# One attention program per pair of sequences in place of three, with row maxima computed beside the exponentials

## The diff under test

The three programs become one. The row maxima are cut into four quarters (a sequence and half of its heads), of 16 units with two heads each. Quarter 0 is computed ahead of the exponentials, each later quarter beside the exponentials of the one before it. A unit is two matmuls of 64 rows each, one from the upper and one from the lower 64 rows of `q_T` and `k_T`, into two banks, and one VectorE reduction over both banks. The scores for the exponentials are also matmuls of 64 rows, and their exponentials are taken one bank at a time from a ring of three banks. `k_T` has half its size and no zeros. The context is copied out by ScalarE instead of VectorE. GpSimd splits three of the four query and key tiles instead of two, and fills the constants of the slots during the second normalization. The diff, without the code that it removes and that is printed above, and without unchanged helpers:

```diff
         @block.gpsimd
         def _(g):
-            for k in range(4):
+            def raised(k):
                 z = st[:, 1 + k // 2, half(k % 2)]
                 g.wait_ge(pow_in, k + 1)
                 g.tensor_tensor(z, z, t.mhalf[:, 0:HALF], ALU.pow).then_inc(pow_out, 1)
+
+            def blanked(slots, s):
+                e = slots[:, s, :, :].rearrange("p g (k d) -> p g k d", d=AD)
+                g.memset(e[:, :, 5:8:2, :], 0.0).then_inc(blank, 1)
+
+            blanked(t.kx, 0)
+            blanked(t.kx, 1)
+            blanked(t.qs, 0)
+            raised(0)
+            blanked(t.qs, 1)
+            g.wait_ge(blank, 2)
+            for s in range(2):
+                g.memset(t.kx[:, s, :, MAX_AT:MAX_AT + 3], 1.0).then_inc(blank, 1)
+            raised(1)
+            g.memset(t.va[:, :, :, :, AD:32], 1.0).then_inc(blank, 1)
+            raised(2)
+            raised(3)
 
...
         @block.scalar
         def _(a):
-            for k in range(2):
-                rows = slice(64 * k, 64 * k + 64)
-                a.activation(t.kT[rows, :, 1 - k:AH:2, :].rearrange("p s h i -> p (s h) i"),
-                             bc(t.ones[rows, 0:1].unsqueeze(2), 64, AH, L), ACT.Copy, scale=0.0).then_inc(k_zero, 1)
...
+def attention(nc, t):
...
     x = p.sb("qk_f32", [128, 2, 2, TQ * HID])
     re = p.sb("qk_rest", [128, 2, TQ * HID])
-    bank = [p.ps(f"att_ps{b}", [128, 512]) for b in range(6)]
-    tb = [p.ps(f"tr_ps{b}", [128, 8, 128], BF16) for b in range(2)]
-    (init, qkv_ps, x_ok, va_ok, hi_ok, slots_ok, tr_ps, tr_ok, odd_ok, vch, gch) = (p.sem(n) for n in (
-        "slots_init", "qkv_ps", "x_ok", "va_ok", "hi_ok", "slots_ok", "tr_ps", "tr_ok", "odd_ok", "vch_s", "pool_chain_s"))
-    largest = RowMaximum(p, t, 0, bank[0:3], tb)
-    side = [(s, w) for s in range(2) for w in range(2)]
-    eights = lambda s, w: (t.qs, kx)[w][:, s, :, :].rearrange("p g (k d) -> p g k d", d=AD)
+    mx = p.sb("row_max", [128, 2, TQ, AH])
+    mr = p.sb("max_rest", [128, TQ, AH // 2])
+    PR = 3
+    pt = p.sb("probs", [128, PR, 4, 512])
+    mb = [p.ps(f"max_ps{b}", [128, 2, 512]) for b in range(2)]
+    RING = 3
+    sc = [p.ps(f"sT_ps{b}", [128, 512]) for b in range(RING)]
+    cx = p.ps("ctx_ps", [128, 512])
+    as_blocks = lambda bank: bank[:, :].bitcast(BF16).rearrange("p (b z) -> p b z", b=8)
+    tb = [as_blocks(sc[2]), as_blocks(cx)] + [mb[0][:, k, :].bitcast(BF16).rearrange("p (b z) -> p b z", b=8) for k in range(2)]
+    qkv = {(0, 0): mb[0][:, 0, :], (0, 1): mb[0][:, 1, :], (0, 2): mb[1][:, 0, :],
+           (1, 0): mb[1][:, 1, :], (1, 1): sc[0][:, :], (1, 2): sc[1][:, :]}
...
+    rows2 = [slice(0, 64), slice(64, 128)]
+    QUARTERS = [(s, hh) for s in range(2) for hh in range(2)]
+    PAIRS_Q = TQ * AH // 4
+    STEPS = 8
+    LAST = len(QUARTERS) * STEPS - 1
...
+    def again_bank(i, j):
+        return as_blocks(sc[(4 * STEPS * i + 1 + j) % RING])
...
         def _(g):
-            for s, w in side:
-                e = eights(s, w)
-                g.memset(e[:, :, 5:8:2, :], 0.0).then_inc(init, 1)
-            g.memset(t.va[:, :, :, :, AD:32], 1.0).then_inc(init, 1)
-            g.wait_ge(init, 5)
-            for s in range(2):
-                g.memset(kx[:, s, :, MAX_AT:MAX_AT + 3], 1.0).then_inc(init, 1)
-            parts(g, gch, 1, 0)
-            parts(g, gch, 1, 1)
+            link = linker(g, gch)
+            for n, (s, w) in enumerate(((0, 1), (1, 0), (1, 1))):
+                if n:
+                    g.wait_ge(slots_ok, n)
+                parts(g, link, s, w, re[:, 1, :]).then_inc(slots_ok, 1)
...
+            def maxima(u):
+                if u >= len(QUARTERS) * PAIRS_Q:
+                    return
+                s, hh = QUARTERS[u // PAIRS_Q]
+                q, h2 = u % PAIRS_Q // 4, 4 * hh + u % 4
+                if u >= 2:
+                    pe.wait_ge(max_ok, u - 1)
+                else:
+                    pe.wait_ge(x_ok, 2 + u)
+                    pe.wait_ge(va_ok, 1)
+                if u == 2 * PAIRS_Q:
+                    pe.wait_ge(tr_ok, 3 * TQ)
+                for r in range(2):
+                    m = pe.matmul(mb[u % 2][:, r, :], t.qT[rows2[r], s, h2, q * 128:(q + 1) * 128], t.kT[rows2[r], s, h2, :],
+                                  start=True, stop=True)
+                m.then_inc(max_ps, 1)
+
+            def again(i):
+                s, hh = QUARTERS[i]
+                pe.wait_ge(neg_ok, i + 1)
+                if i:
+                    pe.wait_ge(exp_ok, 4 * STEPS * i)
+                else:
+                    pe.wait_ge(tr_ok, 3 * TQ)
+                    pe.wait_ge(x_ok, 4)
+                    pe.wait_ge(va_ok, 2)
+                for j in range(2):
+                    for q in range(TQ):
+                        for b in range(2):
+                            at = 8 * q + 4 * hh + 2 * j + b
+                            m = pe.transpose(again_bank(i, j)[:, 2 * q + b, :], blocks(s, 0)[:, at * 128:(at + 1) * 128],
+                                             t.identb[:, :])
+                    m.then_inc(again_ps, 1)
+
+            def score(n):
+                M, e = divmod(n, 4)
+                if M > LAST:
+                    return
+                i, m = divmod(M, STEPS)
+                s, hh = QUARTERS[i]
+                h2, r, keys = 4 * hh + 2 * (m // TQ) + e // 2, e % 2, m % TQ
+                if m == 0 or m == TQ:
+                    pe.wait_ge(again_ok, 2 * i + 1 + (e >= 2 or m == TQ))
+                if n >= RING:
+                    pe.wait_ge(exp_ok, n - RING + 1)
+                pe.matmul(sc[n % RING][:, :], t.kT[rows2[r], s, h2, keys * 128:(keys + 1) * 128], t.qT[rows2[r], s, h2, :],
+                          start=True, stop=True).then_inc(sc_ps, 1)
+
+            def values(M):
+                i, m = divmod(M, STEPS)
+                s, hh = QUARTERS[i]
+                g, keys = 2 * hh + m // TQ, m % TQ
+                pe.wait_ge(exp_ok, 4 * (M + 1))
+                if not keys:
+                    if M:
+                        pe.wait_ge(cx_ok, M // TQ)
+                    else:
+                        pe.wait_ge(tr_ok, 3 * TQ)
+                for j in range(4):
+                    last = pe.matmul(cx[32 * j:32 * j + 32, :], t.va[:, s, keys, 4 * g + j, :], pt[:, M % PR, j, :],
+                                     start=keys == 0, stop=keys == TQ - 1)
+                last.then_inc(cx_ps, 1)
...
+            for n in range(2 * TQ):
+                turned(n)
+            pe.wait_ge(tr_ok, TQ)
+            pe.wait_ge(k0_ok, TQ)
+            for u in range(PAIRS_Q):
+                maxima(u)
+                if 2 <= u < 10:
+                    turned(2 * TQ + u - 2)
+            maxima(PAIRS_Q)
+            maxima(PAIRS_Q + 1)
+            again(0)
+            maxima(PAIRS_Q + 2)
+            for n in range(RING):
+                score(n)
+            maxima(PAIRS_Q + 3)
+            for M in range(LAST + 1):
+                i, m = divmod(M, STEPS)
+                u = PAIRS_Q + 2 * M + 2
+                score(4 * M + 3)
+                if m:
+                    maxima(u)
+                if m < STEPS - 1:
+                    score(4 * M + 4)
+                    score(4 * M + 5)
+                    score(4 * M + 6)
+                    values(M)
+                    if m:
+                        maxima(u + 1)
+                else:
+                    values(M)
+                    maxima(u + 1)
+                    if i + 1 < len(QUARTERS):
+                        again(i + 1)
+                    maxima(u + 2)
+                    for e in range(RING):
+                        score(4 * M + 4 + e)
+                    maxima(u + 3)
...
+            def copied_again(i):
+                s, hh = QUARTERS[i]
+                for j in range(2):
+                    a.wait_ge(again_ps, 2 * i + j + 1)
+                    h2 = 4 * hh + 2 * j
+                    a.activation(t.qT[:, s, h2:h2 + 2, :].rearrange("p b (q t) -> p q b t", q=TQ),
+                                 again_bank(i, j).rearrange("p (q b) t -> p q b t", q=TQ), ACT.Copy).then_inc(again_ok, 1)
+
+            def context(G):
+                s, g = divmod(G, 4)
+                a.wait_ge(cx_ps, TQ * (G + 1))
+                a.activation(t.cx[:, g, :, s, :], cx[:, :].rearrange("p (c t) -> p c t", c=TILES), ACT.Copy).then_inc(cx_ok, 1)
+
+            ready(0, 1)
             ready(0, 0)
-            ready(0, 1)
             values(0)
-            for n in range(TQ):
-                transposed(n)
             ready(1, 0)
-            for n in range(TQ, 2 * TQ):
-                transposed(n)
+            for q in range(TQ):
+                copied(2 * q)
             ready(1, 1)
             values(1)
             for n in range(2 * TQ, 4 * TQ):
-                transposed(n)
-            for q in range(TQ):
-                largest.copy_again(a, q)
+                copied(n)
+            copied_again(0)
```

(120 more changed lines are left out.)

102 lines of the change are left out of this document (10 added, 92 removed).

## The computation

```python
h = rmsnorm(X, norm1_w)
q = (h @ wq).reshape(B, S, N_HEADS, D_HEAD)   # N_HEADS = 16, D_HEAD = 8
k = (h @ wk).reshape(B, S, N_HEADS, D_HEAD)
v = (h @ wv).reshape(B, S, N_HEADS, D_HEAD)
scores = jnp.einsum('bshd,bthd->bhst', q, k) * scale
attn = jax.nn.softmax(scores, axis=-1)
ctx = jnp.einsum('bhst,bthd->bshd', attn, v).reshape(B, S, d)
X = X + ctx @ wo
```

## The kernel as it stood

| what | value |
|---|---|
| median of 3 runs | 3367.02 us |
| profiled execution, its own time | 3356.59 us |
| span of its profile | 3355.0 us |
| PE busy over the span | 2524.5 us, 75% |
| DVE busy | 1908.8 us, 57% |
| ACT busy | 1605.3 us, 48% |
| POOL busy | 1109.4 us, 33% |

### One profiled run, no edit

The page is one execution under the profiler, slowest core; times in us unless marked ns, Lnnn a source line. Parts: engine busy times, 40 slices in busy tenths (PEclk is TensorE's granted clock), DMA queues, the critical chain, the costliest instruction groups (busy, mean ns, idle before and its releaser), DMA issues. The chain is left out here.

```text
span 3355.0 us, 76135 instructions
## 1 busy us (share of the span) xinstructions
PE 2524.5 (75%) x32295; PEld 1710.3 (51%) x32383; DVE 1908.8 (57%) x3721; ACT 1605.3 (48%) x2425; POOL 1109.4 (33%) x1371
## 2 busy tenths in 40 slices
PE   3688775789577877588956888758895788775888
PEld 2466664236356666423635666642363566663235
DVE  4566644735557564573455767457355566635734
ACT  3555534552455553455245455345525555534551
POOL 2464643000246554400024555430003455443000
PEclk9798887899669888788967888878896689877889
DMA  1000000010000000001000000000100000000010
GB/s 53 2 2 3 2 3 1 1 43 1 14 2 2 2 2 3 1 1 43 1 14 2 2 2 2 2 1 1 43 1 13 2 2 2 2 2 1 1 43 7
DMA packets 34671, 27.33 MB, mean 8 GB/s; under 512 B 4990, under 2 KB 33670, under 8 KB 34310
## 3 DMA queue, kind: packets, MB, share of 16 engines
q1 hardware_dynamic: 34310, 22.23, 2.5%
HBM read 20.13 MB, written 2.10 MB: 7 GB/s over the span
## 5 line engine op out<-in xcount | busy, mean ns | idle before, releaser
L977 DVE SCALAR_TENSOR_TENSOR conv_acc<-conv_in,taps,conv_acc 128x512 f32<-128x512 f32 x576 | 551.2, 957 | 273.9 <-ACT conv_acc L790 260.0
L1549 ACT ACTIVATE probs<-sT_ps 128x1024 f32<-128x1024 f32 x256 | 247.6, 1021 | 79.3 <-PE sT_ps L1512 77.6
L509 PE MATMUL conv_ps<-hT,w_kqv 128*128 128x259 f32 x768 | 259.7, 469 | 11.1 <-ACT conv_in L784 8.7
L526 PE MATMUL work_ps<-ident,conv_in 128*128 128x128 f32 x768 | 142.8, 317 | 141.5 <-ACT conv_in L805 113.9
L1156 POOL TENSOR_TENSOR kq_ss<-kq_ss,minus_half 128x16 f32<-128x16 f32 x48 | 144.5, 3010 | 245.7 <-DVE kq_ss L988 245.3
L805 ACT ACTIVATE conv_in<-conv_acc 128x512 f32<-128x512 f32 x192 | 120.6, 628 | 206.8 <-DVE conv_acc L977 206.1
L1721 ACT ACTIVATE gate_silu<-gate_ps 128x512 f32<-128x512 f32 x144 | 85.6, 597 | 265.0 <-PE up_ps L1688 264.2
L1637 POOL TENSOR_TENSOR st_c<-st_c,minus_half 128x4 f32<-128x4 f32 x8 | 9.5, 1193 | 594.8 <-DVE st_c L1655 594.8
L1320 DVE TENSOR_REDUCE row_max<-max_ps 128x1 f32<-128x512 f32 x256 | 164.4, 685 | 70.8 <-PE max_ps L1315 70.3
L526 PEld LDWEIGHTS work_ps<-ident,conv_in 128*128 128x128 f32 x768 | 99.9, 161 | 184.7 <-ACT conv_in L805 143.5
L509 PEld LDWEIGHTS conv_ps<-hT,w_kqv 128*128 128x128 f32 x768 | 160.4, 230 | 56.0 <-issue 22.1
(11 more groups left out here) (310 smaller groups left out, 5976.4 us busy)
## 6 DMA issues: line engine op xcount, KB each, us to landing
gate_up_w<-in_L_ffn_e_gate SPq DMA_DIRECT2D x4, 1024.0 KB, 5.5
gate_up_w<-in_L_ffn_e_up SPq DMA_DIRECT2D x4, 1024.0 KB, 7.8
down_w<-in_L_ffn_e_down SPq DMA_DIRECT2D x8, 512.0 KB, 9.8
x<-in_L_attn_hidden_states SPq DMA_DIRECT2D x8, 256.0 KB, 4.1
out<-h_ffn SPq DMA_DIRECT2D x16, 128.0 KB, 2.5
w_kqv<-in_L_attn_Wv SPq DMA_DIRECT2D x1, 768.0 KB
wg<-in_L_attn_Wg SPq DMA_DIRECT2D x1, 768.0 KB
wo<-in_L_attn_Wo SPq DMA_DIRECT2D x1, 768.0 KB
```

The lines of the kernel that those rows point to most:

```text
L509: m = pe.matmul(cv[:, s, 0:PAD + N], t.w[:, w * 128:(w + 1) * 128], t.hT[:, s, start:start + PAD + N], start=True, stop=True)
L526: m = pe.transpose(o[:, c * 128:(c + 1) * 128], sl[:, b % 2, c, :, :].rearrange("p s t -> p (s t)"), t.ident[:, :])
L977: ve.scalar_tensor_tensor(out=ac[:, b % 2, :, :], in0=pre[:, b % 2, :, j:j + N], scalar=t.taps[:, w, j:j + 1], in1=ac[:, b % 2, :, :], op0 ...
L1549: a.activation(pt[:, m % PR, 2 * pair:2 * pair + 2, :], sc[n % RING][:, :, :], ACT.Exp).then_inc(exp_ok, 1)
```

## A guess before measuring

DVE bounds sequence 0's maxima, PE its exponentials, ACT those beside sequence 1. Earlier exponentials, less 89 us of steps and 13 of quarter ends, end near 1548 instead of 1563.5: 62 to 68 us in all, 3302 us (3245 to 3350).

## On the chip

Faster: a run takes 1.7% less time than it did.

Measured in one set of runs, the changed kernel took 3310.68 us (median of 4, 3297.35 to 3316.27) and the kernel before 3367.16 us; the ratio is 0.9834 with a 95% interval of 0.9810 to 0.9858. The profiled execution has a span of 3314.7 us against 3355.0. Of the four executions of the kernel with two quarters ahead, further down, one took 4040.28 us at a mean granted clock of 0.55, and its ratio is taken from the other three.

A forecast was written before the change was run, and what follows sets the result against it.

The forecast's parts named there:

- The first exponential comes about 26 us earlier in a round: Exposed maxima before the exponentials: quarter 0 ends near 1440 instead of 1460, exponentials start near 1445 instead of 1471.
- the splits: Splits ahead of the maxima: one or two us won, helping quarter 0 end near 1440 instead of 1460.
- the first term: Exposed stage: 64 reductions (40 us) become 16 of two banks, about 19 us.
- The zero fill of the keys returns nothing: Normalization: the zero fill hid behind DVE's work there, so dropping it returns nothing.
- A step of four exponentials takes 2.9 us beside maxima and 2.65 without; 89 us for 32 steps: Exponentials: the fourth waits for a score queued behind a score, values (1.07) and maxima; about 89 us for 32 steps.
- The clock: PE clock: no term of the sum; only the slow case had narrow matmuls losing it, at about 3385 us.
- the opposite case: Array halves don't overlap, clock lost: step 3.5 us, quarter ends 6, about 3385 us; chance of slower 0.06.
- The end of a quarter costs 4.4 us: Three quarter ends: each adds transposes and two copies of 1.02 in series, about 4.4 us, 13 together.
- 15 to 16 us a round, 62 to 68 in all: Whole attention: end near 1548 instead of 1563.5, a gain of 15 to 16 us in each of four rounds.

## Looking back

### Why the prediction was right

The forecast was 3302 us, with a range of 3245 to 3350; the kernel took 3310.68 us, 56 us less than before. The main cause is that 16 units of row maxima, and no longer the equivalent of 32 (64 reductions of one bank), stand ahead of the exponentials, while the rest runs beside exponentials that last long enough to cover it. The first exponential of a round comes 27.0 to 27.7 us earlier. With a second quarter of the maxima put back ahead, it came 18.8 us later again and the kernel took 3420.2 us, slower than before the change. That figure holds a loss of clock as well; with the clock all but full in both (score matmuls over 128 rows) the second quarter ahead cost 53 us (3348.33 against 3295.16). The other parts of the change together account for some 15 us: with two quarters ahead and 128 rows the kernel took 3348.33 us against 3363.11 before the change, and 64 rows side by side in place of 128 in turn made no difference in the medians (3298.75 and 3295.16). Those 15 us are an earlier first exponential, by 8.5 us in the first round, less a stage behind it that is 4.8 us longer.

Point by point:

- *The first exponential comes about 26 us earlier in a round, since 64 reductions (40 us) shrink to 16 of two banks (19 us), the splits give one or two us and the transposes before the exponentials get fewer.* Measured 27.6 us (88.1 to 60.5 us into the round): the 64 reductions took 39.1 us and the 16 take 18.2, the first maximum comes 1.4 us earlier, and the rest, some 5 us, lies between the last reduction and the first exponential. Right. Nearly all of the first term is that half as many maxima stand ahead, and not that a reduction is wider: for all of them, 32 wide reductions took 37.95 us.
- *The zero fill of the keys returns nothing.* 14 us of zero fill on ScalarE had gone from the normalization, and the projections behind it still began 18.98 us into the round, where it had been 18.65: right. VectorE was busy with the normalization for 14.4 us of that stretch before and 14.5 after.
- *A step of four exponentials takes 2.9 us beside maxima and 2.65 without; 89 us for 32 steps.* This term was mis-sized. At the full clock steps took 2.61 and 2.39 us. The mechanism was right: the fourth score stands behind the values (1.06 us) and a unit of maxima, and ScalarE waited 0.54 us for it. I counted more latency on that chain than there was. The sum left out that ScalarE now copies the context between exponentials: the step with such a copy in its middle, one in each quarter, took 3.15 us.
- *The clock.* It was in the sum nowhere; it stood only in the opposite case, as narrow matmuls losing the clock. It was lost: 37.4 us of the stage of the exponentials were at half clock in three of four rounds, and 10.2 us in the second; 24 us of the 37.4 lie in the steps without maxima, which took 3.69 us there. The stage took 109.3 us in the three rounds and 101.5 in the second, against 102 to 103 forecast and 91.8 before. At full clock throughout it would have taken about 98 us (an estimate: 101.1 us with score matmuls over 128 rows and no half clock, less 0.22 us for each of 15 steps). So the steps that were too long and the missing clock partly made up for each other, and that the total came this close is in part luck.
- *The end of a quarter costs 4.4 us.* Measured 4.49 us. Right.
- *15 to 16 us a round, 62 to 68 in all.* Four times 15 to 16 is 60 to 64, so by its own terms the forecast was 3303 to 3307 us. Measured 10.0, 18.0, 10.4 and 10.4 us. In the profiled executions 8.6 us of their sum went in the stage between rounds, which the change doesn't touch; in a second profile of the same kernel that was 4.7 us (1598.4 against 1593.7 us).
- *The opposite case: the halves don't overlap and the clock is lost, 3385 us.* The halves do overlap. With all score matmuls on the lower 64 rows, so that they couldn't, the kernel took 3511.8 us: the way to the other side was real, and I had put it too low. The step with maxima grew by 0.22 us at full clock and took 5.38 us at half; the rest was the clock, 110.7 instead of 37.4 us at half clock in the stage of the exponentials, and in the last round all of its 164.0 us.

Busy time alone doesn't sort these runs: PE was busy 96% of the stage with lower rows only and had a mean granted clock of 0.62, and 88% with 128 rows and had 0.98. In one round with lower rows only it was busy 161.61 of 164.00 us and had 0.50 throughout. The Trainium skill, TensorE: Matmul & The Clock Gate, Part 1: The HAM clock gate, says that a monitor sets the clock, between 1.2 and 2.4 GHz, by how busy TensorE has recently been. The two levels are those that these traces show; if busy means the engine's time, these numbers differ from the page, and the measurement decides: here the rows that a matmul uses weigh in, unless it is the multiplied values, which differ between the two kernels too.

### What to carry to other kernels

When one engine's work stands exposed before a stage that another engine fills, count how much of it that stage can cover per step, and cut it so that only the first portion stands ahead; here one further quarter ahead cost 13 us a round at full clock and 27 to 30 in the kernel's own form. Two matmuls on half the rows side by side shorten a step that waits for them, but look at the granted clock of the stage before counting that as gain: here 64 rows side by side and 128 rows in turn came out even in the medians, and 64 rows in turn were the worst by far. A forecast for a stage like this should give its price at both clock levels (2.39 and 3.69 us for a step without maxima), as the clock differed between rounds of one execution.

### What the runs showed that I had not expected

In these runs the granted clock goes with the rows that matmuls use, not only with how long PE is busy. (The kernels with 128 rows in turn also multiply other values, and no run separates the two.) For the stage from first exponential to last context copy, first round (second round for the row marked *):

| score matmuls | PE busy | mean granted clock | at half clock |
|---|---|---|---|
| before: 128 rows, half of the keys zeros | 83.09 of 91.8 us | 0.95 | 9.7 us |
| 64 rows, side by side | 92.29 of 109.4 us | 0.83 | 37.4 us |
| 64 rows, side by side, two quarters ahead* | 103.05 of 118.9 us | 0.69 | 74.5 us |
| 64 rows, in turn | 138.84 of 144.9 us | 0.62 | 110.7 us |
| 128 rows, in turn | 90.51 of 102.4 us | 0.98 | 3.4 us |
| 128 rows, in turn, two quarters ahead | 83.80 of 96.6 us | 1.00 | 0 us |

In the first round of the changed kernel the clock was at half from 603.5 to 620.5, from 668.3 to 675.2 and from 695.6 to 719.5 us:

```profile
core 0: us, PE busy (x) PEld busy (x) DVE busy (x) ACT busy (x) POOL busy (x), PEclk, DMA share, GB/s
589.80:603.50 13.70, 8.89 (x88) 4.65 (x86) 13.70 (x13) 10.06 (x10) 3.96 (x4) 1.00 0.00 1
603.50:613.90 10.40, 6.93 (x33) 2.48 (x33) 9.58 (x14) 3.22 (x3) 0.00 (x0) 0.50 0.00 0
695.60:719.50 23.90, 21.66 (x74) 2.80 (x74) 0.00 (x0) 14.08 (x28) 0.00 (x0) 0.50 0.00 0
```

The first fall came after 13.7 us of exposed maxima in which PE was busy 8.89 us with 64-row matmuls and transposes, and the clock came back amid the exponentials. The last stretch began 1.2 us after the first exponential of the last quarter (694.41 us) and lasted through nearly all steps without maxima; with two quarters ahead, which leaves 16 such steps, three of four rounds spent nearly all of them at half clock. Over 128 rows those steps kept the full clock but for 3.4 us. Why the clock came back sooner in some rounds and executions than in others stays open: the same kernel had 10.2 to 37.4 us of a stage at half clock in one execution and 13.7 to 37.4 in another, and its two sets of runs had medians of 3310.68 and 3298.75 us.
